# A place for each pair's statistics, and the last six pairs' statistics taken one tile apart

### Which function is being tuned?

```python
def _layernorm(x, axis=-1, eps=1e-05):
    m = jnp.mean(x, axis=axis, keepdims=True)
    v = jnp.var(x, axis=axis, keepdims=True)
    return (x - m) / jnp.sqrt(v + eps)

# attention on _layernorm(x)
qkv = x @ W_attn
...
q = _apply_rope(q.astype(jnp.float32), sin, cos).astype(x.dtype)
k = _apply_rope(k.astype(jnp.float32), sin, cos).astype(x.dtype)
scores = jnp.einsum('bkgqd,bkld->bkgql', qg, k) / D_K ** 0.5
probs = jax.nn.softmax(scores, axis=-1)
ctx = jnp.einsum('bkgql,bkle->bkgqe', probs, v)
return ctx @ W_out + b_out

# the layer
x = x + _L0_attn_ref(_layernorm(x, axis=-1), ...)
x = x + _L0_ffn_ref(_layernorm(x, axis=-1), ...)
```

### What was edited?

The three small buffers get a place for each of the 16 pairs, and the waits that guarded their reuse go. On VectorE, statistics of pairs 2 to 9 stay behind tiles 0, 2, ... 14; those of pairs 10 to 15 stand behind tiles 15, 16, ... 20 (before: 16, 18, ... 26). ScalarE's and GpSimd's programs keep their order.

```diff
-        pair_stats = sb("pair_stats", [P, 4, 6])
-        pair_var = sb("pair_var", [P, 4, 2])
-        pair_rstd = sb("pair_rstd", [P, 4, 2])
+        pair_stats = sb("pair_stats", [P, TILES // 2, 6])
+        pair_var = sb("pair_var", [P, TILES // 2, 2])
+        pair_rstd = sb("pair_rstd", [P, TILES // 2, 2])
...
-                    if i >= 4:
-
-                        dve.wait_ge(a_var, i - 3)
-                    nc.vector.bn_stats(pair_stats[:, i % 4, :],
+                    nc.vector.bn_stats(pair_stats[:, i, :],
                                        xs[:, 2 * i:2 * i + 2, :].rearrange("p t d -> p d t")).then_inc(a_norm, 1)
...
                     if t >= 2:
                         low_parts(t - 2)
-                    if t % 2 == 0 and t // 2 + 2 < pairs_in:
+
+                    if t % 2 == 0 and t // 2 + 2 < pairs_in - 6:
                         statistics(t // 2 + 2)
+                    if 0 < t - (TILES // 2 - 2) <= 6:
+                        statistics(t - (TILES // 2 - 2) + pairs_in - 7)
...
                     act.wait_ge(a_norm, i + 1)
-                    if i >= 4:
-
-                        act.wait_ge(a_rstd, i - 3)
-                    nc.scalar.activation(pair_var[:, i % 4, :],
+                    nc.scalar.activation(pair_var[:, i, :],
```

More of the change, by code:

```diff
@@ L655, in deviation @@
                     pool.wait_ge(a_var, i + 1)
-                    nc.gpsimd.tensor_tensor(pair_rstd[:, i % 4, :], pair_var[:, i % 4, :], neg_half[:, :],
+                    nc.gpsimd.tensor_tensor(pair_rstd[:, i, :], pair_var[:, i, :], neg_half[:, :],
                                             ALU.pow).then_inc(a_rstd, 1)
@@ L858, in products @@
                     cv, sv = (a[:, p, :].rearrange("p (h i) -> p h i", i=DK) for a in (rope_c, rope_s))
-                    scale = pair_rstd[:, i % 4, t % 2:t % 2 + 1]
+                    scale = pair_rstd[:, i, t % 2:t % 2 + 1]
                     def table(k, lo, hi):
@@ L1056, in variance @@
                     act.wait_ge(a_norm, i + 1)
-                    if i >= 4:
-                        act.wait_ge(a_rstd, i - 3)
-                    nc.scalar.activation(pair_var[:, i % 4, :],
-                                         pair_stats[:, i % 4, :].rearrange("p (t k) -> p t k", k=3)[:, :, 2],
+                    nc.scalar.activation(pair_var[:, i, :],
+                                         pair_stats[:, i, :].rearrange("p (t k) -> p t k", k=3)[:, :, 2],
                                          ACT.Copy, bias=EPS, scale=1.0 / D).then_inc(a_var, 1)
@@ L1076, in values_out @@
                     nc.scalar.activation(values[:, t, :], ps[:, bank_v, 0:KV * DV], ACT.Copy,
-                                         scale=pair_rstd[:, t // 2 % 4, t % 2:t % 2 + 1]).then_inc(a_v, 1)
+                                         scale=pair_rstd[:, t // 2, t % 2:t % 2 + 1]).then_inc(a_v, 1)
                 def high_parts(t):
```

### What does the profiler show before the change?

The page is one execution under the profiler, slowest core; times in us unless marked ns, Lnnn a source line. Parts: engine busy times, 40 slices in busy tenths (PEclk is TensorE's granted clock), DMA queues, the critical chain, the costliest instruction groups (busy, mean ns, idle before and its releaser), DMA issues.

```text
span 1182.5 us, 19650 instructions
## 1 busy us (share of the span) xinstructions
PE 1148.3 (97%) x5956; PEld 502.7 (43%) x5956; DVE 849.1 (72%) x1193; ACT 994.2 (84%) x2106; POOL 820.0 (69%) x861
## 2 busy tenths in 40 slices
PE   7898899999999999999999999999999999999998
PEld 6873223333333333333333333333333333333687
DVE  6896667777777777777777777777777777774387
ACT  4567888998999888999989889989998899898564
POOL 6865997677777777677776776777777777778500
PEclk9998999999999999999999999999999999999999
DMA  9934101111111111111111111111111111100012
GB/s 293 290 122 133 48 26 38 42 42 43 42 43 39 34 42 42 42 42 43 39 34 36 37 40 42 42 43 43 42 34 39 42 42 42 43 2 3 1 63 81
DMA packets 57594, 66.19 MB, mean 56 GB/s; under 512 B 24481, under 2 KB 34962, under 8 KB 57490
## 3 DMA queue, kind: packets, MB, share of 16 engines
q1 hardware_dynamic: 56798, 63.75, 18.6%
q10 hardware_dynamic: 692, 1.18, 0.3%
HBM read 49.17 MB, written 15.73 MB: 55 GB/s over the span
## 4 chain that ended last, share of the span: by engine, by line
PE 86%; DVE 4%; POOL 4%; issue 2%; DMA 2%; ACT 1%; SPq 1%; POOLq 0%; ACTq 0%; DVEq 0%
PE ps L1272 40%; PE ps L1240 17%; PE ps L1259 10%; PE ps L1296 10%; PE ps L1287 3%; PE ps L1183 2%; POOL key_sums L623 2%; PE ps L1337 2%; DMA qk_parts<-late 1%; POOL xs L712 1%; DVE negm L790 1%; PE ps L1207 1%; PE ps L400 1%; DVE late L884 1%; DVE rope_s L865 1%
## 5 line engine op out<-in xcount | busy, mean ns | idle before, releaser
L790 DVE TENSOR_REDUCE negm<-ps 128x1 f32<-128x1024 f32 x512 | 625.8, 1223 | 269.1 <-PE ps L1240 266.0
L1031 ACT ACTIVATE probs<-ps 128x512 f32<-128x512 f32 x1024 | 557.9, 603 | 70.4 <-PE ps L1259 70.0
L623 POOL TENSOR_TENSOR key_sums<-key_sums,probs 128x512 f32<-128x512 f32 x384 | 490.6, 1278 | 173.2 <-ACT probs L1031 162.9
L1272 PE MATMUL ps<-probs,values 128*64 128x512 f32 x2048 | 550.0, 615 | 0.2 <-DVE ctx_even L806 0.2
L977 ACT ACTIVATE ps<-ps,negm 128x1024 f32<-128x1024 f32 x256 | 279.6, 1092 | 3.2 <-DVE negm L790 2.7
L1240 PEld LDWEIGHTS ps<-k,q 48*128 48x128 f32 x1024 | 95.9, 184 | 415.7 <-issue 201.0
L1240 PE MATMUL ps<-k,q 48*128 48x512 f32 x1024 | 256.6, 498 | 7.7 <-ACT ps L977 3.6
L1259 PE MATMUL ps<-q,k 50*128 50x512 f32 x1024 | 212.6, 411 | 4.0 <-ACT probs L1031 3.9
L1272 PEld LDWEIGHTS ps<-probs,values 128*64 128x64 f32 x2048 | 107.0, 135 | 157.8 <-ACT probs L1031 93.2
L620 POOL TENSOR_TENSOR key_sums<-probs 128x512 f32<-128x512 f32 x64 | 81.8, 1278 | 69.8 <-ACT probs L1031 69.8
L1296 PE MATMUL ps<-wo_h,late 128*128 128x256 f32 x512 | 122.1, 304 | 1.0 <-DVE q L391 1.0
(11 more groups left out here) (94 smaller groups left out, 957.7 us busy)
## 6 DMA issues: line engine op xcount, KB each, us to landing
q<-qk_parts SPq DMA_DIRECT2D x384, 64.0 KB, 2.6
qk_parts<-late SPq DMA_DIRECT2D x16, 512.0 KB, 4.0
k<-qk_parts SPq DMA_DIRECT2D x62, 128.0 KB
out_dram<-values SPq DMA_DIRECT2D x16, 256.0 KB, 2.1
k<-qk_parts SPq DMA_DIRECT2D x62, 64.0 KB
xs<-in_L_attn_x_dram SPq DMA_DIRECT2D x7, 512.0 KB, 6.4
probs<-in_x_dims_dram SPq DMA_DIRECT2D x5, 512.0 KB, 4.4
qk_parts<-late SPq DMA_DIRECT2D x16, 128.0 KB, 4.3
```

Source lines behind the costliest of these rows:

```text
L623: nc.gpsimd.tensor_tensor(total, total, new, ALU.add).then_inc(b_sum, 1)
L790: nc.vector.tensor_reduce(negm[:, pb % 4, j % TPB:j % TPB + 1], ps[:, bank:bank + 2, :], AX.XY, ALU.max, negate=True).then_inc(b_max, 1)
L1031: nc.scalar.activation(probs[:, n % RING, h, :], ps[:, bank_scores(n, h), :], ACT.Exp).then_inc(b_exp2, 1)
L1272: mm = nc.tensor.matmul(ps[h * DV:(h + 1) * DV, bank_ctx, :], values[:, rows, g * DV:(g + 1) * DV], probs[:, n % RING, h, :], start=(kt == ...
```

### What were the times without the change?

| what | value |
|---|---|
| median of 3 runs | 1186.1 us (1185.36 to 1188.09) |
| the profiled execution's own time | 1184.33 us |
| its span | 1182.5 us |
| granted TensorE clock, mean | 0.996 |
| TensorE busy | 1148.3 us (97%) |
| ScalarE busy | 994.2 us (84%) |
| VectorE busy | 849.1 us (72%) |
| GpSimd busy | 820.0 us (69%) |
| statistics of the pairs | 16, from 6.0 to 78.7 us, 0.70 us each |

### Faster or slower?

Run time stayed within half a per cent, down by 0.19%.

| what | before | after |
|---|---|---|
| median of 12 runs | 1186.82 us (1185.36 to 1188.09) | 1183.82 us (1183.24 to 1186.54) |
| ratio after / before | | 0.9981 (95%: 0.9973 to 0.9989) |
| the profiled execution's own time | 1184.33 us | 1183.36 us |
| its span | 1182.5 us | 1181.5 us |
| VectorE busy, whole span | 849.1 us | 849.3 us |

The ratio is worth 0.0019 x 1186.8 = 2.3 us, with an interval of 1.3 to 3.2 us. The difference of the medians is 3.0 us; the medians lie further apart than the means (2.3 us), because four of the twelve runs after took 1185.6 to 1186.5 us and the other eight 1183.2 to 1184.3.

The account below looks back on a forecast made before the run. VectorE was taken to set the first stage's pace once maxima begin; three statistics leaving at 0.63 us gave 1186.1 - 1.9 = 1184.2 us, put at 1184.4 for TensorE's thin margin, range 1181.5 to 1187.3.

Parts of the forecast that it names:

- VectorE sets the pace, and a statistic costs 0.63 us there: First stage, from the first tile with a maximum: VectorE has no gap; a tile takes 2.63 us, with statistics 3.27.
- TensorE, at 2.6 us per tile, can nearly follow 2.63, and may keep a few tenths: First stage, tiles with maxima: TensorE's share lies just under VectorE's pace; its thin margin moves the forecast from 1184.2 to 1184.4 us.
- The idle time ahead of the full stretch takes the moved statistics: VectorE's gaps of 2.65 us at 54.66 and 1.08 us at 59.53 fit two and one extra statistics, 0.63 us each.
- The places and the waits that go bring nothing: First stage, other statistics' buffers: the waits that go away end no visible idle time, so nothing is counted for them.
- The strongest way to slower: Before the first maximum: x's last rows land about 56.4 us, pair 14's statistics near 57.2; 3 us slip, 1188.5 us; slower 0.10.
- The sum, 1.9 us, in full at the end: Three statistics leave the maxima stretch, 3 x 0.63 = 1.9 us; the program is serial, so attention starts that much sooner.

### Why was the prediction right, and where it had luck?

The main cause of the measured outcome: VectorE sets the pace of the first stage while it takes row maxima, three of its statistics left that stretch, and they went into time in which VectorE waited anyway. From the second maximum to the twelfth of twelve it took 28.31 us before and 26.46 after, 1.85 us less; that is 0.62 us for each of three. The measured ratio 0.9981 (0.9973 to 0.9989) is worth 2.3 us.

- *VectorE sets the pace, and a statistic costs 0.63 us there.* Right. With the three statistics taken a second time at their old places, the stretch was 28.30 us again and the ratio to before 0.9998 (0.9989 to 1.0007).
- *TensorE, at 2.6 us per tile, can nearly follow 2.63, and may keep a few tenths.* It could follow, and the 0.2 us added to the forecast for it were not needed: two tiles went from 5.90 to 5.27 us with 5.17 us of TensorE in both.
- *The idle time ahead of the full stretch takes the moved statistics.* Right, though the second of the two gaps lies behind the first maximum; only from the second maximum on is VectorE full. The two gaps went from 2.65 and 1.08 us to 2.06 and 0.54, and the second maximum began at 61.58 us against 61.67.
- *The places and the waits that go bring nothing.* Right: with them alone the kernel took 1.0004 (0.9995 to 1.0013) of the time before, and with the order alone, 4 places and their waits, 0.9985 (0.9976 to 0.9994).
- *The strongest way to slower, a late load of x's last rows: 1188.5 us if it slips by 3 us.* It did not come about, and that was partly luck: the margin was smaller than the 0.8 us that 56.4 against 57.2 us suggested. The load was asked for at 46.83 us and landed after 10.0 us, about 56.8, and pair 14's statistics began at 57.07. In six profiles of nearly the same kernel this load took 9.2 to 11.2 us; at 11.2 us it would have landed about 58.0, an estimate, and VectorE would have stood almost 1 us. With pair 15's statistics put ahead as well, the load took 11.1 us and VectorE did stand 0.62 us waiting for it. The price of 1188.5 us does not follow from the prediction's own numbers either: a slip of 3 us past a margin of 0.8 us stalls VectorE for 2.2 us, which added to 1184.2 gives 1186.4. The Trainium skill, page "DMA: Bandwidth & Descriptors", section "Queues, rings and completion order", says that descriptors are consumed in ring order on each DMA engine. No run here shows whether that is what makes this load slow: the two loads of x before it also stand behind stores and a load of x by dimension, and they took 5.4 to 8.0 us.
- *The sum, 1.9 us, in full at the end.* The term was right: 1.85 us. The first attention block was done 2.17 us sooner in the profiled pair; the other 0.3 us are the accidents of two executions. From the twelfth maximum to the next pair of maxima took 6.52 us before and 6.28 after, because the three transposes of the last tile took 0.87 us before and 0.62 after: the granted clock had already fallen in one and was just falling in the other. The second maximum, in turn, came 0.09 us sooner.

TensorE's transposes of the last tile before, and the stretches around them:

```profile
94.61 0.87 PE L1350 MATMUL ps<-id,qkr 128*128 128x128 f32 x3 [0.82 <-DVE late L884]
```

```profile
92.80:94.60 1.80, 0.96 (x5) 0.52 (x6) 0.56 (x1) 0.48 (x1) 0.37 (x1) 0.76 0.98 277
94.60:95.60 1.00, 0.99 (x5) 0.67 (x5) 0.00 (x0) 0.08 (x1) 0.00 (x0) 0.50 0.87 291
```

The same after:

```profile
92.68 0.62 PE L1347 MATMUL ps<-id,qkr 128*128 128x128 f32 x3 [0.82 <-DVE late L881]
```

```profile
90.90:92.68 1.78, 0.95 (x6) 0.50 (x6) 0.56 (x1) 0.48 (x1) 0.35 (x1) 1.00 0.98 267
92.68:93.68 1.00, 1.00 (x5) 0.56 (x5) 0.00 (x0) 0.35 (x1) 0.00 (x0) 0.64 0.92 293
```

The third number from the end is the granted clock: 0.50 (1.2 GHz) before and 0.64 after. It is not a gift of the change. With the places alone, in the old order, those transposes took 0.52 us, and with the statistics taken twice 0.88 us. In all six profiles the distance from the twelfth maximum to the next pair follows them: 6.18 us where they took 0.52 (twice), 6.28 at 0.62, 6.33 at 0.67, 6.52 at 0.87 and 6.54 at 0.88. The Trainium skill, page "TensorE: Matmul & The Clock Gate", section "Part 1: The HAM clock gate (the "warmup" mystery)", says that the gate runs free of the kernel's start and that the point of a transition varies between runs; the rows agree, from 0.52 to 0.88 us for the same three transposes.

The 2.17 us held until the ninth block, were 0.84 at the 63rd, and the profiled spans differ by only 1.0 us. That loss belongs to the execution and not to the change. The kernel with the places alone, in the old order, lost as much over the attention stage (1.26 us), and the kernel with the new order and 4 places lost 1.33 us. The kernel with pair 15's statistics put ahead too, which has the new order and 16 places, kept 2.62 of its 2.66 us up to the 61st block. The profiles that lost show 558.7 to 558.8 us in 1024 of ScalarE's instructions and 491.5 us in 384 of GpSimd's; the one that did not shows 558.0 and 490.5, like the profile of before (557.9 and 490.6). What makes one execution slower by such a share is open. The runs alone don't tell 1.9 from 2.2 us.

### What carries over to other kernels?

A small operation on an engine without a gap costs its full pitch, and moving it to a stretch where the same engine waits for another gives that back, as long as its inputs have landed by then. Count the places first: here six operations moved and only three left the full stretch. When the effect is a fifth of a per cent, measure it by the distance between two landmarks of the trace, one on each side of the change, and not by the spans, nor by when a landmark comes: the subtraction behind the late store, ahead of the full stretch, began anywhere between 54.03 and 55.86 us in the six profiles.

### What did the runs show of the hardware?

- VectorE's statistics over 128x512 f32 last 0.69 to 0.71 us in the profile, but the next instruction begins 0.61 to 0.63 us after them, and the stretch pays the latter: 1.85 us for three.
- The three 512 KB loads of x issued from about 30 us on took 5.4 to 11.2 us from issue to landing in six profiles, and the last of them was always the slowest, at 9.2 to 11.2 us. A wait that is absent in one trace (57.07 us) is a wait of 0.62 us when the consumer comes about 0.4 us sooner and the load lands about 0.4 us later.
- The granted clock at the end of the first stage fell in the last tile's transposes in some profiles and ahead of them or behind them in others, and three transposes took 0.52 to 0.88 us for it.
- Two of the six profiled executions ran 1024 of ScalarE's instructions in 557.9 to 558.0 us and 384 of GpSimd's in 490.5 to 490.6, and four in 558.7 to 558.8 and 491.5, with mean granted TensorE clocks of 0.993 to 0.996 in both groups. Over the attention stage the four lost 1.3 us against the profile of before, more than half of the effect studied here.
